# Down products of narrow passes with the relu outputs stationary, output rows without transposes, and each chunk's transposes ahead of its last down step

### Which function is being tuned?

```python
tokens = layernorm(x)                                  # 2048 x 512
probs = softmax(tokens @ gate_w)                       # 8 experts
expert_idx = argmax(probs)                             # at most CAP = 640 tokens each
expert_input = einsum("tec,td->ecd", sec_mask, tokens)
h = relu(einsum("ecd,edf->ecf", expert_input, w1))     # "up":   512 -> 2048
expert_output = einsum("ecf,efd->ecd", h, w2)          # "down": 2048 -> 512
x = x + einsum("tec,ecd->td", combine_weights, expert_output)
```

### What does the change do?

In a pass of at most 256 tokens the down step takes 128 tokens of the relu output as stationary operand and 512 columns of w2 as the moving one, in two PSUM tiles with tokens on the partitions: six matmuls of 512 columns. ScalarE and VectorE copy one tile each, VectorE adds the residual straight from the copies, and TensorE only raises the semaphore in place of `final`. In every chunk the transposes (`turned`) and the register updates for the next chunk stand ahead of the last down step. The loop runs one time more: its first turn does the first rows' transposes, and the width is chosen by another tree of branches, narrow first. Waits on `lo_ready` and `hl_ready` that others cover are left out. GpSimd drains at the start of each pass's scatters, and not once behind the loop.

```diff
         xres = fb[:, seg:2 * seg].rearrange("p (c n) -> p c n", c=NSEG)
         yT_flat = fb[:, 4608:]
         yT = yT_flat[:, 0:KD * HALF].rearrange("p (k n) -> p k n", k=KD)
+        y_rows = yT_flat[:, 0:2 * D].rearrange("p (c n) -> p c n", c=2)
 
         ident = sb("ident", [P, P], F32)
         tri = sb("tri", [P, P], BF16)
...
         pool_s = sem("pool_chain")
         pool_tick = sem("pool_tick")
         vec_tick = sem("vec_tick")
+        act_tick = sem("act_tick")
         pe_tick = sem("pe_tick")
         sync_tick = sem("sync_tick")
         scal_ready = sem("scal_ready")
...
             residual(0)
             gather(2)
             with pool.Fori(1, n_pass) as p:
+                nc.gpsimd.drain()
                 for c in range(NSEG):
                     scatter(p, c)
                 for c in range(NSEG):
...
                 with pool.If(p + 1 < n_pass):
                     gather(p + 2)
                     pool.nop()
-            nc.gpsimd.drain()
             for c in range(NSEG):
                 scatter(n_pass, c)
 
...
 
             def y_copy(p):
 
-                act.wait_ge(y_done, NF * p)
-                for k in range(2):
-                    nc.scalar.activation(yT[:, k, :], y_acc[k][:, 0:HALF], ACT.Copy).then_inc(yt_act, 1)
+                wait_apart(act, y_done, NF * p, act_tick)
+                with act.If_lt(pass_tokens, WIDTHS[0] + 1):
+                    nc.scalar.activation(y_rows[:, 0, :], y_acc[0][:], ACT.Copy).then_inc(yt_act, 2)
+                with act.Else():
+                    for k in range(2):
+                        nc.scalar.activation(yT[:, k, :], y_acc[k][:, 0:HALF], ACT.Copy).then_inc(yt_act, 1)
 
             def split_after_hi(p, s):
                 for item, (b, j) in split_after(s):
...
                 xT_copy(0, c)
             act.wait_ge(tab_ready, 1)
             n_pass = act.value_load(tab_i[0:1, 3, 0:1], min_val=E, max_val=E + MAX_OVER)
+            pass_tokens = act.alloc_register("act_pass_tokens")
+            act.reg_mov(pass_tokens, HALF)
             with act.Fori(0, n_pass) as p:
                 with act.If(p > 0):
                     y_copy(p)
...
                     nc.scalar.activation(h_hi[:, s % 2, :], row_acc[s % 2][:, 0:HALF], ACT.Relu) \
                         .then_inc(hh_ready, 1)
                     split_after_hi(p, s)
+                    if s == NF - 3:
+                        act.reg_load(pass_tokens, tab_i[0:1, 2, bass.ds(p, 1)])
                     if s >= NF - 3:
                         with act.If(p + 1 < n_pass):
                             split_after_hi_next(p, s)
...
                                 x_hi.bitcast(F32), ALU.subtract).then_inc(xt_lo, 1)
 
             def y_copy(p):
-                dve.wait_ge(y_done, NF * p)
-                for k in range(2, KD):
-                    v.tensor_copy(yT[:, k, :], y_acc[k][:, 0:HALF]).then_inc(yt_vec, 1)
+                wait_apart(dve, y_done, NF * p, vec_tick)
+                with dve.If_lt(pass_tokens, WIDTHS[0] + 1):
+                    v.tensor_copy(y_rows[:, 1, :], y_acc[1][:]).then_inc(yt_vec, 2)
+                with dve.Else():
+                    for k in range(2, KD):
+                        v.tensor_copy(yT[:, k, :], y_acc[k][:, 0:HALF]).then_inc(yt_vec, 1)
 
             def final(done, c):
 
                 n = SLOT_TILES[c]
-                dve.wait_ge(fin_full[c], done + 1)
-                dve.wait_ge(x1_in[c], 32 * done)
-                v.scalar_tensor_tensor(out=xres[0:n, c, :], in0=tp[c % 2][0:n, :], scalar=p_s[0:n, c:c + 1],
-                                       in1=xres[0:n, c, :], op0=ALU.mult, op1=ALU.add).then_inc(fin_ready[c], 1)
+
+                def add(y):
+                    v.scalar_tensor_tensor(out=xres[0:n, c, :], in0=y, scalar=p_s[0:n, c:c + 1],
+                                           in1=xres[0:n, c, :], op0=ALU.mult, op1=ALU.add).then_inc(fin_ready[c], 1)
+
+                with dve.If_lt(pass_tokens, WIDTHS[0] + 1):
+                    wait_apart(dve, x1_in[c], 32 * done, vec_tick)
+                    if c < 2:
+                        wait_apart(dve, (yt_act, yt_vec)[c], 2 * done + 2, vec_tick)
+                        add(y_rows[:, c, :])
+                    else:
+                        dve.sem_inc(fin_ready[c], 1)
+                with dve.Else():
+                    wait_apart(dve, fin_full[c], done + 1, vec_tick)
+                    wait_apart(dve, x1_in[c], 32 * done, vec_tick)
+                    add(tp[c % 2][0:n, :])
 
             def split_after_lo(p, s):
                 for k, (item, (b, j)) in enumerate(split_after(s)):
...
             dve.wait_ge(prob_set, 1)
             dve.sem_inc(fin_ready[2], FIN_0[2])
             n_pass = dve.value_load(tab_i[0:1, 3, 0:1], min_val=E, max_val=E + MAX_OVER)
+            pass_tokens = dve.alloc_register("vec_pass_tokens")
+            dve.reg_mov(pass_tokens, HALF)
             with dve.Fori(0, n_pass) as p:
                 with dve.If(p > 0):
                     y_copy(p)
...
                                            in1=h_hi[:, s % 2, :].bitcast(F32), op0=ALU.max,
                                            op1=ALU.subtract).then_inc(hl_ready, 1)
                     split_after_lo(p, s)
+                    if s == NF - 3:
+                        dve.reg_load(pass_tokens, tab_i[0:1, 2, bass.ds(p, 1)])
                     if s >= NF - 3:
                         with dve.If(p + 1 < n_pass):
                             split_after_lo_next(p, s)
...
             last.then_inc(counts_done, 1)
             tokens(PARTS[2], 3)
 
+            def turned_or_rows(count, c):
+
+                with pe.If_lt(count, WIDTHS[0] + 1):
+                    pe.sem_inc(fin_full[c], 1)
+                with pe.Else():
+                    final(c)
+                pe.nop()
+
             def rows_turned(c):
 
                 n = SLOT_TILES[c]
...
                     last = nc.tensor.transpose(tp[c % 2][:, k * P:(k + 1) * P], yT_flat[:, at:at + P], ident[:])
                 last.then_inc(fin_full[c], 1)
+
             def up(q, i, w, x_hi, x_lo):
 
                 pe.wait_ge(lo_ready, SPLIT_0 + 2 * FC * q + 2 * i + 1)
-                pe.wait_ge(hl_ready, FC * q + i + 1)
                 for k in range(KD):
                     at = i * STEP + k * P
                     for m, (a, b) in enumerate(((hi, x_hi), (hi, x_lo), (lo, x_hi))):
...
                                   start=(k == 0 and m == 0), stop=(k == KD - 1 and m == 2))
                 last.then_inc(h_full, 1)
 
+            def down_rows(q, i):
+
+                if i == FC - 1:
+                    pe.wait_ge(lo_ready, SPLIT_0 + 2 * FC * q + 2 * i + 2)
+                pe.wait_ge(hl_ready, FC * q + i + 3)
+                at = i * STEP
+                for c in range(2):
+                    for a, b in ((h_hi, hi), (h_hi, lo), (h_lo, hi)):
+                        last = mm(y_acc[c][:], a[:, i % 2, c * P:(c + 1) * P], b[:, 1, at:at + D],
+                                  start=False, stop=False, skip_group_check=True)
+                last.then_inc(y_done, 1)
+
             def down(q, i, w):
 
-                pe.wait_ge(lo_ready, SPLIT_0 + 2 * FC * q + 2 * i + 2)
+                if w == WIDTHS[0]:
+                    down_rows(q, i)
+                    return
+
+                if i == FC - 1:
+                    pe.wait_ge(lo_ready, SPLIT_0 + 2 * FC * q + 2 * i + 2)
                 pe.wait_ge(hl_ready, FC * q + i + 3)
                 for k in range(KD):
                     at = i * STEP + k * P
...
                                   start=False, stop=False, skip_group_check=True)
                 last.then_inc(y_done, 1)
 
-            def fresh_sums(p, j):
-
-                with pe.If(j == 0):
+            chunk_no = pe.alloc_register("chunk_no")
+            pass_no = pe.alloc_register("pass_no")
+            part_no = pe.alloc_register("part_no")
+            n_turns = pe.alloc_register("n_turns")
+            tokens = pe.alloc_register("tokens")
+            tokens_before = pe.alloc_register("tokens_before")
+            tokens_next = pe.alloc_register("tokens_next")
+
+            def fresh_sums(p):
+
+                with pe.If_eq(part_no, 0):
                     pe.wait_ge(yt_act, 2 * p + 2)
                     pe.wait_ge(yt_vec, 2 * p + 2)
                     for k in range(KD):
...
                 with pe.Else():
                     pe.nop()
 
-            def chunk(p, j, q, w, x_hi, x_lo):
-                pe.wait_ge(xt_lo, NSEG * (p + 1))
+
+            def turned(p):
+
+                with pe.If_lt(part_no, 2):
+                    with pe.If_eq(part_no, 0):
+                        wait_apart(pe, fin_ready[2], p + 1, pe_tick)
+                        turned_or_rows(tokens_before, 0)
+                        wait_apart(pe, gathered[0], 16 * (p + 2), pe_tick)
+                        rows_turned(0)
+                    with pe.Else():
```

(142 more changed lines are left out.)

### Where does the old version spend its time?

How to read it: one execution, slowest core, us unless ns; L and a number is a source line. 1 busy time by engine, 2 the same in 40 slices (tenths; PEclk the granted TensorE clock), 3 DMA queues, 4 the chain that set the end, 5 groups by cost and what they waited for, 6 DMA issues and landing times.

```text
span 663.9 us, 13601 instructions
## 1 busy us (share of the span) xinstructions
PE 597.0 (90%) x4240; PEld 555.6 (84%) x4241; DVE 412.0 (62%) x866; ACT 296.8 (45%) x577; POOL 135.4 (20%) x186
## 2 busy tenths in 40 slices
PE   1699999999972799999999999999999999999992
PEld 1478778888861799999999999999999999999991
DVE  7997686666764356666666566656555666565541
ACT  1788363333211345444544455444444544454430
POOL 3200121101014301001600520420241060060032
PEclk9999999999985799999999999999999999999997
DMA  8604495455112434543554455444463366344211
GB/s 320 251 1 191 149 321 191 179 190 191 48 64 60 158 126 157 202 196 138 200 229 165 160 194 229 180 175 148 192 243 142 146 225 238 142 166 189 86 36 36
DMA packets 21399, 110.45 MB, mean 166 GB/s; under 512 B 5101, under 2 KB 5117, under 8 KB 10752
## 3 DMA queue, kind: packets, MB, share of 16 engines
q1 hardware_dynamic: 12816, 89.15, 35.6%
q0 software_dynamic: 8560, 21.01, 9.0%
HBM read 100.30 MB, written 13.64 MB: 172 GB/s over the span
## 4 chain that ended last, share of the span: by engine, by line
PE 79%; DVE 7%; issue 7%; ACT 3%; DMA 1%; POOL 1%; POOLq 1%; DVEq 0%; SPq 0%; ACTq 0%
PE row_acc L1282 30%; PE y_acc L1293 28%; PE row_acc L1146 11%; PE y_acc L1093 2%; PE y_acc L1140 2%; PE tp L1264 2%; PE tp L1272 2%; ACT hi L469 1%; DVE bn L682 1%; PE row_acc L1083 1%; PE tp L1130 1%; DVE lo L628 1%; DMA fb<-gnn_weight 1%; DVE fb L742 1%; PE tp L1104 1%
## 5 line engine op out<-in xcount | busy, mean ns | idle before, releaser
L1282 PE MATMUL row_acc<-S,hi 128*128 x1024 | 201.2, 293 | 21.1 <-issue 20.9
L1293 PE MATMUL y_acc<-fr,hi 128*128 128x256 f32 (+3 forms) x1024 | 196.4, 288 | 0.0
L1282 PEld LDWEIGHTS row_acc<-S,hi 128*128 128x128 f32 x1024 | 163.1, 192 | 28.6 <-issue 28.6
L796 DVE TENSOR_TENSOR lo<-raw,hi 128x512 fp32r<-128x512 f32 x256 | 165.4, 687 | 2.7
L1293 PEld LDWEIGHTS y_acc<-fr,hi 128*128 128x128 f32 x1024 | 161.2, 190 | 0.0
L1282 PE MATMUL row_acc<-S,lo 128*128 x512 | 148.1, 289 | 0.0
L1293 PE MATMUL y_acc<-fr,lo 128*128 128x256 f32 (+3 forms) x512 | 147.2, 287 | 0.0
L526 ACT ACTIVATE hi<-raw 128x512 fp32r<-128x512 f32 x256 | 146.3, 623 | 0.0
L1049 DVE SCALAR_TENSOR_TENSOR fr<-row_acc,fr 128x320 fp32r<-128x320 f32 x128 | 62.7, 489 | 129.6 <-ACT fr L605 129.6
L605 ACT ACTIVATE fr<-row_acc 128x320 fp32r<-128x320 f32 x128 | 56.1, 438 | 166.6 <-PE row_acc L1282 165.9
L1282 PEld LDWEIGHTS row_acc<-S,lo 128*128 128x128 f32 x512 | 98.2, 192 | 0.0
(11 more groups left out here) (194 smaller groups left out, 534.5 us busy)
## 6 DMA issues: line engine op xcount, KB each, us to landing
raw<-experts SPq DMA_DIRECT2D x64, 1024.0 KB, 6.0
raw<-adj_tiles SPq DMA_DIRECT2D x16, 1024.0 KB, 5.6
out_rows<-fb POOLq DMA_DIRECT2D x16, 256.0 KB, 2.4
xn_rows<-x POOLq DMA_DIRECT2D x16, 256.0 KB, 2.3
x<-x_rows SPq DMA_DIRECT2D x3, 1024.0 KB, 10.4
fb<-gnn_weight SPq DMA_DIRECT2D x2, 512.0 KB, 4.9
x<-x_rows SPq DMA_DIRECT2D x2, 512.0 KB, 6.6
fb<-xn_rows,idx_g POOLq DMA_INDIRECT x24, 6.1
```

What stands on the lines that cost most here:

```text
L796: v.tensor_tensor(piece(lo, slot, j), piece(raw, item % RING, j), piece(hi, slot, j).bitcast(F32), ALU.subtract).then_inc(lo_ready, 1)
L1282: last = mm(row_acc[i % 2][:, 0:w], a[:, 0, at:at + P], b(k, w), start=(k == 0 and m == 0), stop=(k == KD - 1 and m == 2))
L1293: last = mm(y_acc[k][:, 0:w], a[:, 1, at:at + P], b[:, i % 2, 0:w], start=False, stop=False, skip_group_check=True)
```

### What were the times without the change?

| | |
|---|---|
| median of three runs | 665.81 us (665.25 to 667.21) |
| the profiled execution: own time, span | 665.54 us, 663.9 us |
| mean granted TensorE clock | 0.97 |
| PE, PEld busy | 597.0 us (90%), 555.6 us (84%) |
| DVE, ACT, POOL busy | 412.0 us (62%), 296.8 us (45%), 135.4 us (20%) |
| PE work in 381 to 430 us of the span | 47.76 of 49 us, clock 1.00 |
| DMA | 110.45 MB, mean 166 GB/s |

### Did it help?

Change in run time: -4.3%.

The changed kernel takes 637.22 us (median of four runs, 636.82 to 637.36) against 665.9 us before: ratio 0.9566, 95% interval 0.9549 to 0.9583, 28.7 us less. The prediction was 651 us with a range of 643 to 660, so the direction held and the gain came out at twice its size. The profiled execution has a span of 635.1 us where the one before had 663.9 us.

The account below looks back on a forecast made before the run. TensorE was taken as the bound in the expert stage. Down products (about 4 us), output transposes (5 us) and chunk boundaries (8 us) sum to 17 us, less 2 us for branches inside down steps: 651 us, range 643 to 660.

Parts of the forecast that it names:

- half of the boundaries' cost is hidden: Between TensorE's chunks: 18.6 us of weight-load waits at 32 boundaries; queued products cover half, 8 us gained.
- The step that left the drain off the path: At pass ends: GpSimd's drain falls where it waits anyway, so it is off the path; no gain counted.
- Down products: Narrow passes' down steps: 6 products of 512 columns replace 12 of 256, 0.06 us less per step, about 4 us.
- Output transposes: Narrow passes: each drops three groups of four transposes, 1.3 us a pass, 5 us over four.
- The route to slower that the prediction named: Chunk boundaries: stream breaks, far jumps add 0.6 us at each of 32, nothing hidden; 676 us, slower by over 0.3% 0.07.

### Why the gain was twice what was predicted

**Main cause.** The time fell by 28.7 us, and the largest part is TensorE's idle time between chunks. Before, transposes, branches and the choice of a width stood behind a chunk's last down step, and TensorE ran dry while its sequencer went through them: 21.1 us beyond products and transposes over the chunks, 3.3 us after the change. With these parts put back behind the last down step, and all else as changed, the kernel took 676.1 us instead of 637.2 us. The same idle time was then 36.9 us, more than before the change, so it is the place that hides it and not cheaper control work. The place needs a fitting layout of the loop's bodies with it, as told below. Placed between the last two down steps, the work is split over two covers of 1.4 us. I read this from the order of the code: the step before covers the branches of the transposes, the step behind the loop's branch and the next chunk's addresses. No run shows the split itself.

**The failed step: half of the boundaries' cost is hidden.** The prediction took 18.6 us of waits, gave 8 us of them back, and charged 2 us for branches inside the down steps. So it had a net 6 us here. The measured gain is 17.8 us, and what is left over all chunks, the branches inside included, is 3.3 us. The mechanism was right, the term was mis-sized by 12 us; this alone is most of the miss of 14 us. The rest is the kernel's end, 4.5 us shorter, less 2 us for the trade of stalls below and smaller terms. The rows it rested on, 0.40 us of idle time and 1.4 us of queued products, already allowed it: the cover was three times the gap. But the gap is not all of the sequencer's work, since the queued transposes covered some: before, it was 0.40 us behind eight transposes and 0.74 us at a boundary that has none (timeline of PE before, at the end of the first pass):

```profile
273.46 0.51 PE L1282 MATMUL row_acc<-S,hi 128*128 x2 [0.74 <-issue]
```

The cover was nearly used up: with the three register updates alone put behind the last down step the median was 640.7 us, and the trace has about 0.1 us more at a boundary.

**The step that left the drain off the path.** The prediction said that GpSimd's drain falls where it waits anyway. In the passes it does; but the change also takes a drain away ahead of the last three scatters, where it stood on the path. GpSimd's last scatters began 9.59 us after its last work before, and 5.83 us after. With one drain put back there, and none in the passes, the kernel took 640.7 us, 3.5 us more. The end from the last product on got 4.5 us shorter in all, from 14.9 to 10.4 us; the other 1.1 us goes with the transposes' place, since the kernel before with them alone moved ahead takes 13.8 us there.

**Down products: right.** Predicted 0.06 us for each of 64 steps, about 4 us; measured 1.44 against 1.39 us, 3.2 us. **Output transposes: right.** Predicted 5 us; the 12 groups left out are 5.2 us at their measured 0.43 us each. With w2 stationary and the output transposes in every pass again, and all else as changed, a narrow pass took 2.2 us longer, 8.7 us over four, for both terms together; that kernel took 649.9 us, with the rest of its 12.7 us in a longer wait ahead of the passes.

**The route to slower that the prediction named.** It put jumps between longer bodies at 676 us, with 0.6 us at each boundary and nothing hidden. In the changed kernel that did not happen. On the kernel before, moving only the transposes ahead gave 675.9 us, but by another way than foretold: the narrow boundaries were hidden, and the chunks at and in the passes of 288 and 304 columns lost 35 us at six waits and the slow products behind most of them, with packets of the instruction queue beside the waits (26 in the whole run against 12). Laying the same bodies the other way round, narrow first, with the tree of branches that goes with it, gave 653.3 us. So the layout of the bodies is a part of the gain that the prediction did not see: without it the place of the transposes brings no gain on that loop. That the waits are loads of code is read from the packets beside them; no run shows it in another way.

The Trainium skill, "Runtime: NRT & Kernel Launch", section "Instruction fetch mechanics", says that a taken branch to a page that is not in the small window forces a fetch before execution can go on. The 8.59 us wait with four instruction packets beside it agrees in kind. The same section gives 2048 instructions as what TensorE's memory holds. No run here shows that limit.

**One stall traded for another.** The prediction had no term for either. The kernel before waited 9.63 us at the loop's entry; the changed one waits 1.44 us there and 8.59 us in the first 272 pass. Behind each of the two long waits TensorE works at half the clock for some 5 us. By the sum the trade costs 2 us net (9.6 us gained, 11.7 us lost). That it moves with the layout of the bodies is shown by the old loop with the transposes moved ahead. With the bodies in their old order it waits 7.59 us at the entry and not at all in the first 272 pass; with the narrow body first it waits 8.32 us at the same place as the changed kernel, and 3.74 us in the first pass. Why it comes in the second chunk of that pass and not in the first is open; nothing was tried on it.

### What carries over to other kernels?

Where a loop's branches and addresses leave a gap at its seam, move them between the last two groups of queued work. Here gaps of up to 0.8 us went almost whole behind 1.4 us of queued products, and halving them in the forecast was wrong; but three register updates more behind that cover already showed, so put everything ahead of it that can stand there. Then read the packets of the instruction queue: a loop with several bodies can start to load code in each turn, and the order of the bodies can decide whether the move gains anything: 675.9 us with the widest body nearest the head, 653.3 us with the narrowest, which half of these passes use, against 665.9 us without the move. Look for a drain or a barrier on a side engine just ahead of the last writes; at the end that engine is the path.

### What was not expected of the hardware?

The same bodies in another order, with the tree of branches turned round with them, took 675.9 or 653.3 us. A wait in the passes or at their entry with packets of the instruction queue beside it was 2.7 to 9.6 us long. Behind most of them TensorE worked at the lower clock for a while, but not behind the one of 3.39 us, where the clock stayed at 1.00. This is the answer for windows of the changed kernel (window, its length, busy us and instructions of PE, PEld, DVE, ACT, POOL, granted clock, DMA share, GB/s):

```profile
321.00:329.80 8.80, 0.23 (x2) 0.01 (x1) 0.53 (x1) 0.00 (x0) 1.04 (x1) 0.72 0.12 35
329.80:335.20 5.40, 5.38 (x24) 5.38 (x25) 1.76 (x3) 1.48 (x3) 0.00 (x0) 0.52 0.00 0
335.30:340.00 4.70, 4.70 (x39) 4.70 (x39) 2.82 (x5) 2.95 (x6) 0.00 (x0) 1.00 0.73 254
```

The 24 up products behind the idle 8.8 us took 5.4 us at a clock of 0.52, the level of 1.2 GHz, where 3.1 us are usual; from 335.3 us on the clock was 1.00, 2.4 GHz. So this stall cost about a quarter more than its length, and the six of the kernel with 675.9 us, 23.1 us of waits in chunks with 35 us of excess, about half more.
